# One dense 8192 x 10368 iteration on one core: the order of VectorE's transposes and TensorE's two products within a step

## The chip, the cores and the metric

The kernel runs on one core of a Trainium2 chip. The metric is the device time of one execution in microseconds (us). Engine names follow the profile: PE is TensorE (PEld its weight loads), DVE is VectorE, ACT is ScalarE, POOL is GpSimd, SP is SyncE, which issues most of the DMA transfers.

## The reference, cut to what matters

The input `x` is 32 images of 32 channels of 16 x 16. After a group normalization (`_gn`), a small convolution and a rectifier give the start value of `y`; then five iterations run over one dense matrix `W_exp` of 8192 x 10368 numbers in float32 (about 340 MB):

```python
flat_y = y_pad.reshape(B, -1)          # 32 x 10368
flat_x = x.reshape(B, -1)              # 32 x 8192
def step(fy, _):
    r = flat_x - fy @ W_exp.T          # the first product, 32 x 8192
    e = jnp.sqrt(jnp.sum(r * r))       # one number over all of r
    grad = -(r / e) @ W_exp            # the second product, 32 x 10368
    return (fy - LR * grad, e)
flat_y, energies = jax.lax.scan(step, flat_y, None, length=5)
```

The inner part of the last `flat_y` plus a 1 x 1 convolution of the normalized `x`, plus the unnormalized `x`, is the output. Since `e` only scales the gradient, one pass over the rows of `W_exp` can do both products: for a group of rows it forms that part of `r`, and at once adds that part's share of `r @ W_exp`.

## The kernel before, in words

Each of the five iterations is one pass over `W_exp`. A pass has a head of 128 rows (`HEAD_ROWS`) and then 42 slabs (`SLABS`) of 192 rows (`ROWS`); that is 43 steps (`STEPS`). A slab is stored as four quarters of the 10368 columns on the 128 partitions and comes in six pieces: four main pieces of 1536 KB (each 512 columns of a quarter) and two last ones of 864 and 768 KB. There are two buffers for pieces 1 to 5 (`rest`) and two for piece 0 (`first_piece`).

What one slab S goes through:

- **The turn (VectorE, `turn`, line 420).** The first product needs the slab transposed. VectorE does that in ten chunks of 32 x 32 blocks (8 blocks of columns each, 9 in chunk 8), from the slab into `wT`. There is one `wT` for all slabs, so chunk n waits until TensorE has used chunk n of the slab before (`t_used`), and, where a piece begins, until that piece has landed.
- **The first product (TensorE, `product1`, line 578).** Per block one matmul of a part of `fT` (the turned `y`) with the turned block, summed in a PSUM bank `y_bank`, chunk by chunk as `t_ready` allows. The bank was begun by `minus_x` (line 565), which puts minus `x` there.
- **Copy and fold.** When the last chunk's products are done, ScalarE copies the bank to `y_sb` (line 352), and TensorE folds the four partial sums into one (`fold_y`, line 589, two matmuls).
- **The turn of s (VectorE, `turn_s`, line 456).** The folded result, s (minus r), is transposed from PSUM to `sT`. ScalarE squares and sums it for `e` (line 355).
- **The second product (TensorE, `product2`, line 601, and `product2_last`, line 613).** 96 matmuls with the four main pieces and 24 with the last two, each column width 512, 288 or 256, summed in six PSUM banks over the whole pass. The first raises `main_done`, the second `last_done`; SP waits for these before it loads the slab after next into the same buffer (`load_slab`, line 242).

There is no scheduler: the order on each engine is the order of the code. The steps of slabs 2 to 41 run in a loop of two steps on each engine. Before the change, a step of VectorE is

```python
turn(p, S, 0, b, loads)                # chunk 0 of slab S
turn_s(S - 1, 1 - b, xs_last)          # s of slab S - 1
for n in range(1, CHUNKS):
    turn(p, S, n, b, loads)            # chunks 1 to 9 of slab S
```

and a step of TensorE is: fold of slab S - 1, the first product of chunk 0 of slab S (whose last matmul also waits for `s_ready`), both parts of the second product of slab S - 1, the first product of chunks 1 to 9 of slab S, and `minus_x` for slab S + 1.

At the end of a pass (`pass_end`) there is no next slab to turn at once: s of the last slab is turned right behind the fold, the second product follows, the step size is formed from `e`, the gradient is turned and moved into place and `fT` is updated, with the head of the next pass turned in between. `fill` puts a number of waits that are always fulfilled on TensorE (`FILL`), once before the first matmul and once at the end of each pass but the last.

Of the kernel before, what the change touches and what calls it, by code (L numbers as in the profile page):

```python
# [20 lines left out]
Q = P // QUADS  # L21
# [5 lines left out]
XS = 6  # L27
# [19 lines left out]
PIECE_OF = [0, 0, 1, 1, 2, 2, 3, 3, 4, 5]  # L47
CHUNK_AT = [0, 8, 16, 24, 32, 40, 48, 56, 64, 73, BLOCKS]

FILL = [128, 12, 12, 12, 12]  # L50

# [5 lines left out]
def build(nc, x_in, w_conv_in, w_pieces, w_left, w_right, head_pieces, head_left, head_right, out):  # L59
# [4 lines left out]
    with ExitStack() as ctx:  # L64
# [3 lines left out]
        def sem(name):  # L68
            return ctx.enter_context(nc.semaphore(name))
# [91 lines left out]
        g_zeroed = sem("g_zeroed")  # L161

        landed = [[sem(f"landed{b}_{n}") for n in range(PIECES)] for b in range(BUFS)]
        x_landed = [sem(f"x_landed{b}") for b in range(BUFS)]
        t_ready = sem("t_ready")
        t_used = sem("t_used")
# [35 lines left out]
        @block.sync  # L202
        def _(sp):
            def load_piece(m, p, b, n):
                source = w_pieces[m - 1, n] if n < 4 else (w_left, w_right)[n - 4][m - 1]
                nc.sync.dma_start(piece_of(p, b, n), source).then_inc(landed[b][n], 16)  # L206

            def load_head(p, b):
                for n in range(PIECES):
                    source = head_pieces[0, n] if n < 4 else (head_left, head_right)[n - 4][0]  # L210
                    nc.sync.dma_start(piece_of(p, b, n, HEAD_XS), source).then_inc(landed[b][n], 16)

            for k in range(QUADS):
                sp.dma_start(x_raw[k * C:(k + 1) * C].rearrange("p (i s) -> p i s", s=HW), x_images[k]
                             ).then_inc(x_loaded, 16)
            load_head(0, 0)
            sp.wait_ge(xn_flattened, 1)
            for k in range(QUADS):
                sp.dma_start(xn_images[k], xn_flat[k * C:(k + 1) * C].rearrange("p (i s) -> p i s", s=HW)
                             ).then_inc(xn_stored, 16)  # L220
            for h in range(2):
                sp.wait_ge(conv_relu, QUADS + 2 * h)
                if h == 1:
                    sp.wait_ge(relu_dve, 2)
                for r in range(QUADS):
                    sp.dma_start(f_images[r, h], f0_pad[r * C:(r + 1) * C, h::2]).then_inc(f0_stored, 16)
            sp.wait_ge(f0_stored, 16 * 2 * QUADS)
            for part in range(2):
                cols = slice(0, 2 * BANK) if part == 0 else slice(2 * BANK, QUARTER)
                for q in range(QUADS):  # L230
                    sp.dma_start(f0_rows[q * Q:(q + 1) * Q, cols], f_quarters[q][:, cols]).then_inc(f0_loaded[part], 16)
            sp.wait_ge(res_done, QUADS)
            for k in range(QUADS):
                sp.dma_start(res_images[k], x_raw[k * C:(k + 1) * C].rearrange("p (i s) -> p i s", s=HW)
                             ).then_inc(res_stored, 16)


            load_piece(1, 0, 1, 0)
            sp.wait_ge(f_ready, 6)
            sp.wait_ge(xn_stored, 16 * QUADS)  # L240

            def load_slab(m, S, p, b):

                sp.wait_ge(main_done, S - 1)
                for n in range(4):
                    load_piece(m, p, b, n)
                sp.wait_ge(last_done, S - 1)
                for n in range(4, PIECES):
                    load_piece(m, p, b, n)

            for p in range(PASSES):
                first, b = p * STEPS, p % 2
                if p > 0:

                    sp.wait_ge(main_done, first - 1)
                    sp.wait_ge(last_done, first - 1)
                    load_head(p, b)
                    load_piece(1, p, 1 - b, 0)

                    sp.wait_ge(main_done, first)  # L260
                for n in range(1, 4):
                    load_piece(1, p, 1 - b, n)
                if p > 0:
                    sp.wait_ge(last_done, first)
                for n in range(4, PIECES):
                    load_piece(1, p, 1 - b, n)
                if p == 0:
                    sp.wait_ge(res_stored, 16 * QUADS)
                load_piece(2, p, b, 0)

                sp.wait_ge(main_done, first + 1)
                for n in range(1, 3):
                    load_piece(2, p, b, n)
                sp.wait_ge(last_done, first + 1)
                for n in range(3, PIECES):
                    load_piece(2, p, b, n)
                load_slab(3, first + 3, p, 1 - b)
                with sp.Fori(0, SLABS // 2 - 2) as i:
                    for j in range(2):
                        load_slab(i * 2 + (4 + j), i * 2 + (first + 4 + j), p, (b + j) % 2)  # L280
                load_slab(SLABS, first + SLABS, p, b)

            sp.wait_ge(main_done, PASSES * STEPS - 1)
            sp.wait_ge(last_done, PASSES * STEPS - 1)
            for q in range(QUADS):
                sp.dma_start(res_end[q * Q:(q + 1) * Q], res_quarters[q]).then_inc(res_back, 16)
            sp.wait_ge(summed, 1)
            for q in range(QUADS):
                sp.dma_start(out_quarters[q], result[q * Q:(q + 1) * Q]).then_inc(out_stored, 16)
            sp.wait_ge(out_stored, 16 * QUADS)  # L290
# [80 lines left out]
        def _(dve):  # L371
# [34 lines left out]
                                            gn_pair[:, e, 0:1], gn_sd[:, 4, e:e + 1],  # L406
                                            ALU.subtract, ALU.mult).then_inc(xn_done, 1)

            def turn(p, S, n, b, loads, xs=XS, free=False):

                piece = PIECE_OF[n]
                if STARTS[piece] == CHUNK_AT[n] * Q:
                    dve.wait_ge(landed[b][piece], loads * 16)
                if not free:

                    dve.wait_ge(t_used, S * CHUNKS + (n + 1 - CHUNKS))  # L416
                at, blocks = CHUNK_AT[n] - STARTS[piece] // Q, CHUNK_AT[n + 1] - CHUNK_AT[n]
                to = chunk_of_wT(n, xs).rearrange("p (i x d) -> p x i d", x=xs, d=Q)
                of = piece_of(p, b, piece, xs).rearrange("p (x i a) -> p x i a", x=xs, a=Q)[:, :, at:at + blocks]
                nc.vector.transpose(to, of).then_inc(t_ready, 1)  # L420

            for n in range(EARLY):
                turn(0, 0, n, 0, 1, HEAD_XS, free=True)


            dve.wait_ge(borders, 2)
# [28 lines left out]
                dve.wait_ge(y_folded, S + 1)  # L455
                nc.vector.transpose(sT[:, 0:cols], y_bank[b][:, 0:cols]).then_inc(s_ready, 1)  # L456

            def step(p, S, b, loads, xs_last=XS):
                turn(p, S, 0, b, loads)
                turn_s(S - 1, 1 - b, xs_last)  # L460
                for n in range(1, CHUNKS):
                    turn(p, S, n, b, loads)

            def pass_end(p):
                last, final, b = p * STEPS + SLABS, p == PASSES - 1, p % 2
# [2 lines left out]
                def turn_after(*chunks):  # L468
                    if not final:
                        for n in chunks:  # L470
                            turn(p + 1, after, n, 1 - b, after // 2 + 1, HEAD_XS)

                turn_s(last, b)
                turn_after(0, 1)
# [32 lines left out]

            for p in range(PASSES):
                first = p * STEPS
                step(p, first + 1, 1 - p % 2, (first + 1) // 2 + 1, HEAD_XS)  # L510
                with dve.Fori(0, SLABS // 2 - 1) as i:
                    for j in range(2):
                        step(p, i * 2 + (first + 2 + j), (p + j) % 2, i + ((first + 2 + j) // 2 + 1))
                step(p, first + SLABS, p % 2, (first + SLABS) // 2 + 1)
                pass_end(p)

            dve.wait_ge(f_ready, (PASSES + 1) * 6)
# [8 lines left out]
        def _(pe):  # L526
# [38 lines left out]
                nc.tensor.matmul(y_bank[b][0:B, 0:xs * Q], minus_fold[:, :], x_rows[:, b, 0:xs * Q],  # L565
                                 start=True, stop=False)

            def product1(S, n, b, xs=XS, with_s=False):

                rows = xs * Q  # L570
                y, turned = y_bank[b][:, 0:rows], chunk_of_wT(n, xs)
                pe.wait_ge(t_ready, S * CHUNKS + (n + 1))
                for block in range(CHUNK_AT[n], CHUNK_AT[n + 1]):
                    k, i = block % QUADS, block - CHUNK_AT[n]
                    if with_s and block == CHUNK_AT[n + 1] - 1:

                        pe.wait_ge(s_ready, S)
                    done = nc.tensor.matmul(y[k * B:(k + 1) * B], fT[:, block * B:(block + 1) * B],  # L578
                                            turned[:, i * rows:(i + 1) * rows],
                                            start=(0 < block < QUADS), stop=(BLOCKS - block <= QUADS))  # L580
                done.then_inc(t_used, 1)
# [37 lines left out]
            def step(p, S, b, loads_of_next, xs_last=XS, xs_next=XS, first=False):  # L619

                fold_y(S - 1, 1 - b, xs_last)
                product1(S, 0, b, with_s=True)
                product2(p, 1 - b, xs_last, first)
                product2_last(p, 1 - b, xs_last, first)
                for n in range(1, CHUNKS):
                    product1(S, n, b)
                if xs_next:
                    minus_x(S + 1, 1 - b, loads_of_next, xs_next)
# [96 lines left out]
```

## Time and profile before

| | |
|---|---|
| time, three runs | 4158.37 us median (4155.64 to 4158.63) |
| the profiled execution | 4153.76 us |
| its span, first to last instruction | 4152.0 us |
| PE busy | 3955.8 us (95%) |
| DVE busy | 3810.3 us (92%) |
| ACT busy | 210.9 us (5%) |
| bytes moved by DMA | 1713.55 MB, 413 GB/s over the span |
| granted TensorE clock | 0.997 of full speed |

Busy time is the sum of the instructions' times on an engine. TensorE's matmuls are pipelined and their ends are modelled, so its 95% is not a statement that it has no room. Three things are near their full time at once here (TensorE, VectorE and the DMA engines), so the shares of the page cannot tell which one sets the time; for that one step has to be read instruction by instruction.

### The profile page before, as it was taken

How to read it: one execution, taken by the hardware profiler on the slowest of the kernel's cores; microseconds unless marked ns; L12 is line 12 of the kernel's file. 1: busy time of each engine (PE TensorE's matmuls, PEld its weight loads, DVE VectorE, ACT ScalarE, POOL GpSimd, SP SyncE). 2: the span in 40 equal slices, each digit the busy share in tenths (PEclk: the TensorE clock that was granted, in tenths of full speed). 3: DMA queues.
4: the chain of work that ended last, by engine and by line, in shares of the span. 5: the costliest groups of instructions: out<-in, count | busy, mean ns of one | idle time of the engine just before them, and what ended most of it. 6: DMA issues, size and time to landing. Idle time of an engine off the chain costs nothing.

```text
span 4152.0 us, 190196 instructions
## 1 busy us (share of the span) xinstructions
PE 3955.8 (95%) x88180; PEld 2539.9 (61%) x88180; DVE 3810.3 (92%) x2486; ACT 210.9 (5%) x661; POOL 7.3 (0%) x13
## 2 busy tenths in 40 slices
PE   6999999999999999999999999999999999999998
PEld 4666666656666666566666665666666566666665
DVE  6999999999999999999999999999999899999997
ACT  0000000000000000000000000000000000000000
POOL 0000000000000000000000000000000000000000
PEclk9999999999999999999999999999999999999999
DMA  8999999999999999999999999999999999999997
GB/s 308 418 423 422 423 422 423 422 392 422 423 422 423 422 423 423 388 423 423 423 422 423 422 410 385 422 422 423 422 423 423 413 399 422 423 422 423 422 423 296
DMA packets 201550, 1713.55 MB, mean 413 GB/s; under 512 B 24720, under 2 KB 35824, under 8 KB 91120
## 3 DMA queue, kind: packets, MB, share of 16 engines
q1 hardware_dynamic: 190944, 1706.68, 98.8%
q10 hardware_dynamic: 10512, 5.42, 0.5%
q8 instruction: 84, 1.38, 0.1%
q14 instruction: 10, 0.08, 0.0%
HBM read 1707.52 MB, written 4.47 MB: 412 GB/s over the span
## 4 chain that ended last, share of the span: by engine, by line
PE 44%; DMA 42%; DVE 10%; issue 2%; SPq 1%; DVEq 0%; ACT 0%
DMA slab<-w_pieces 42%; PE bank L601 33%; DVE wT L420 9%; PE bank L578 8%; PE bank L613 2%; PE bank L589 1%; SPq L206 0%; DVE fT L491 0%; PE bank L549 0%; DVEq L416 0%; ACT y_sb L352 0%; DMA slab<-x 0%; PE bank L653 0%; DVE wT L480 0%; DMA slab<-f_scratch 0%
## 5 line engine op out<-in xcount | busy, mean ns | idle before, releaser
L420 DVE STREAM_TRANSPOSE wT<-slab 128x1536 f32<-128x1536 f32 (+2 forms) x2150 | 3670.3, 1755 | 258.5 <-DMA slab<-w_pieces 256.7
L578 PE MATMUL bank<-wT,fT 128*32 128x192 f32 (+1 forms) x34830 | 1617.9, 327 | 115.2 <-DVE wT L420 101.2
L578 PEld LDWEIGHTS bank<-wT,fT 128*32 128x32 f32 x34830 | 1124.1, 110 | 606.1 <-DVE wT L420 233.2
L601 PE MATMUL bank<-slab,sT 32*32 32x512 f32 x40960 | 1417.5, 597 | 12.1 <-issue 8.7
L601 PEld LDWEIGHTS bank<-slab,sT 32*32 32x32 f32 x40960 | 757.5, 103 | 543.1 <-issue 274.7
L613 PE MATMUL bank<-slab,sT 64*64 64x256 f32 (+1 forms) x10240 | 668.8, 394 | 1.8 <-issue 1.8
L613 PEld LDWEIGHTS bank<-slab,sT 64*64 64x64 f32 x10240 | 460.1, 133 | 277.0 <-issue 178.6
L352 ACT ACTIVATE y_sb<-bank 128x192 f32<-128x192 f32 (+1 forms) x215 | 70.9, 330 | 3465.4 <-PE bank L578 3465.4
L589 PE MATMUL bank<-y_sb,fold_to 128*128 128x192 f32 (+1 forms) x860 | 196.3, 351 | 26.6 <-ACT y_sb L352 1.3
L589 PEld LDWEIGHTS bank<-y_sb,fold_to 128*128 128x128 f32 x860 | 133.3, 189 | 106.8 <-ACT y_sb L352 106.8
L456 DVE STREAM_TRANSPOSE sT<-bank 128x384 f32<-128x384 f32 (+1 forms) x215 | 117.1, 545 | 33.5 <-PE bank L589 33.5
L355 ACT ACTIVATE squares<-sT 128x384 f32<-128x384 f32 (+1 forms) x215 | 112.3, 523 | 387.7 <-DVE sT L456 387.7
L565 PE MATMUL bank<-x_rows,minus_fold 128*32 128x192 f32 (+1 forms) x430 | 104.5, 325 | 1.2 <-DVE bank L443 1.2
L565 PEld LDWEIGHTS bank<-x_rows,minus_fold 128*32 128x32 f32 x430 | 47.2, 110 | 24.0 <-issue 2.1
L355 ACT ACTIVATION_READ_ACCUMULATOR squares<-sT (+1 forms) x215 | 40.4, 188 | 0.0
L491 DVE SCALAR_TENSOR_TENSOR fT<-bank,e_col,fT 128x512 f32<-128x512 f32 (+2 forms) x30 | 18.2, 650 | 7.8 <-PE bank L653 7.8
L549 PE MATMUL bank<-wT,squares 32*32 32x256 f32 x576 | 15.0, 457 | 7.7 <-issue 4.1
L480 DVE STREAM_TRANSPOSE wT<-bank 128x512 f32<-128x512 f32 x20 | 12.5, 680 | 6.7 <-PE bank L601 6.7
L549 PEld LDWEIGHTS bank<-wT,squares 32*32 32x32 f32 x576 | 10.9, 114 | 11.4 <-issue 9.6
L535 PE MATMUL bank<-gn_mv,slab 128*128 128x16 f32 x2 | 0.6, 368 | 15.6 <-issue 15.6
L430 DVE TENSOR_SCALAR wT<-bank 128x256 f32<-128x256 f32 x2 | 0.8, 422 | 11.3 <-PE bank L549 11.3
L535 PEld LDWEIGHTS bank<-gn_mv,slab 128*128 128x128 f32 x2 | 0.5, 309 | 15.5 <-issue 15.5
(49 smaller groups left out, 65.2 us busy)
## 6 DMA issues: line engine op xcount, KB each, us to landing
slab<-w_pieces SPq DMA_DIRECT2D x840, 1536.0 KB, 12.7
slab<-w_left SPq DMA_DIRECT2D x210, 864.0 KB, 19.5
slab<-w_right SPq DMA_DIRECT2D x210, 768.0 KB, 20.9
slab<-head_pieces SPq DMA_DIRECT2D x20, 1024.0 KB, 10.0
x_rows<-xn_scratch ACTq DMA_DIRECT2D x210, 24.0 KB, 5.4
slab<-head_left SPq DMA_DIRECT2D x5, 576.0 KB, 13.2
slab<-head_right SPq DMA_DIRECT2D x5, 512.0 KB, 14.0
f_scratch<-wT SPq DMA_DIRECT2D x8, 162.0 KB, 2.7
```

Source lines behind the costliest of these rows:

```text
L352: nc.scalar.activation(y_sb[:, 0:xs * Q], y_bank[b][:, 0:xs * Q], ACT.Copy).then_inc(y_copied, 1)
L355: nc.scalar.activation(squares[:, 0:xs * 2 * B], sT[:, 0:xs * 2 * B], ACT.Square, accum_out=energy[:, bass.ds(m, 1)]).then_inc(squared, 1)
L420: nc.vector.transpose(to, of).then_inc(t_ready, 1)
L456: nc.vector.transpose(sT[:, 0:cols], y_bank[b][:, 0:cols]).then_inc(s_ready, 1)
L480: nc.vector.transpose(gT[:, q * BANK:(q + 1) * BANK], g_bank[q][:, :]).then_inc(g_turned, 1)
L491: nc.vector.scalar_tensor_tensor(here, g_bank[n][:, 0:cols], e_col[:, 3:4], here, ALU.mult, ALU.add).then_inc(f_ready, 1)
L549: last = nc.tensor.matmul(banks[4 * h + k][r * C:(r + 1) * C, 0:HW], w_conv[rows, t, :], padded[rows, 2 * r + h, kh:kh + H, kw:kw + H], st ...
L565: nc.tensor.matmul(y_bank[b][0:B, 0:xs * Q], minus_fold[:, :], x_rows[:, b, 0:xs * Q], start=True, stop=False)
L578: done = nc.tensor.matmul(y[k * B:(k + 1) * B], fT[:, block * B:(block + 1) * B], turned[:, i * rows:(i + 1) * rows], start=(0 < block < Q ...
L589: last = nc.tensor.matmul(to[:, half], fold_to[:, half].rearrange("p q b -> p (q b)"), y_sb[:, 0:xs * Q], start=True, stop=True)
L601: last = nc.tensor.matmul(g_bank[q][n * B:(n + 1) * B, :], sT[rows, at:at + B], piece_of(p, b, n, xs)[rows, x * BANK:(x + 1) * BANK], star ...
L613: last = nc.tensor.matmul(g_bank[4 + pair][2 * h * B:2 * (h + 1) * B, 0:HALVES[h]], sT[rows, 2 * x * B:2 * (x + 1) * B], piece_of(p, b, 4 ...
```

## The change

On VectorE, s of slab S - 1 is turned ahead of all ten chunks of slab S, where before chunk 0 stood ahead of it. On TensorE, the second product of slab S - 1 stands right behind the fold of slab S - 1 (with a wait for `s_ready` in front of it), and the first product of all ten chunks of slab S follows; before, chunk 0's product stood between the fold and the second product. Piece 0 of a slab gets semaphores of its own, one for each `first_piece` buffer and one for the head. The lengths in `FILL` are changed, and each step of TensorE gets one more wait that is always fulfilled. No matmul, transpose or transfer is added or removed.

```diff
-FILL = [128, 12, 12, 12, 12]
+FILL = [120, 10, 10, 10, 10]
...
-                nc.sync.dma_start(piece_of(p, b, n), source).then_inc(landed[b][n], 16)
+                nc.sync.dma_start(piece_of(p, b, n), source).then_inc(landed[b][n] if n else first_landed[(b - p) % 2], 16)
...
                 piece = PIECE_OF[n]
-                if STARTS[piece] == CHUNK_AT[n] * Q:
+                if n == 0:
+                    dve.wait_ge(head_landed if xs == HEAD_XS else first_landed[(b - p) % 2], firsts * 16)
+                elif STARTS[piece] == CHUNK_AT[n] * Q:
                     dve.wait_ge(landed[b][piece], loads * 16)
...
-            def step(p, S, b, loads, xs_last=XS):
-                turn(p, S, 0, b, loads)
+            def step(p, S, b, loads, firsts, xs_last=XS):
                 turn_s(S - 1, 1 - b, xs_last)
-                for n in range(1, CHUNKS):
-                    turn(p, S, n, b, loads)
+                for n in range(CHUNKS):
+                    turn(p, S, n, b, loads, firsts=firsts)
...
                 for block in range(CHUNK_AT[n], CHUNK_AT[n + 1]):
                     k, i = block % QUADS, block - CHUNK_AT[n]
-                    if with_s and block == CHUNK_AT[n + 1] - 1:
-
-                        pe.wait_ge(s_ready, S)
...
                 fold_y(S - 1, 1 - b, xs_last)
-                product1(S, 0, b, with_s=True)
+
+                pe.wait_ge(consts, 1)
+                pe.wait_ge(s_ready, S)
                 product2(p, 1 - b, xs_last, first)
                 product2_last(p, 1 - b, xs_last, first)
-                for n in range(1, CHUNKS):
+                for n in range(CHUNKS):
                     product1(S, n, b)
```

VectorE inside the loop over the slabs, before the change: the first step of the loop, from its start to its second chunk. The row that writes `sT` is the turn of s; those that write `wT` are chunks of the slab.

```order
L511 ISA
L416 ISA
L420 STREAM_TRANSPOSE wT<-slab 128x6x8x32
L456 STREAM_TRANSPOSE sT<-bank 128x384
L416 REGISTER_ALU
L420 STREAM_TRANSPOSE wT<-slab 128x6x8x32
```

The same place after the change, from the end of the first step of the loop (its chunks 8 and 9) to the second step's second chunk:

```order
L425 STREAM_TRANSPOSE wT<-slab 128x6x9x32
L425 STREAM_TRANSPOSE wT<-slab 128x6x8x32
L460 REGISTER_ALU
L461 STREAM_TRANSPOSE sT<-bank 128x384
L421 ISA
L425 STREAM_TRANSPOSE wT<-slab 128x6x8x32
L421 REGISTER_ALU
L425 STREAM_TRANSPOSE wT<-slab 128x6x8x32
```

Between the last chunk of one slab (the row behind the 9-block chunk) and the turn of that slab's s no transpose of the next slab stands any more.

TensorE inside its loop, before: the fold (the row that reads `y_sb`), the eight matmuls of chunk 0, the 96 of the main second product and the first of its last part.

```order
L586 REGISTER_ALU
L589 MATMUL bank<-y_sb,fold_to 128x6x32 x2
L572 ISA
L578 MATMUL bank<-wT,fT 32x192 x8
L601 MATMUL bank<-slab,sT 32x512 x96
L613 MATMUL bank<-slab,sT 64x288 x2
```

The same place after the change, from chunk 9 of the slab before (the last row that reads `wT,fT`) over `minus_x` to the second product:

```order
L580 MATMUL bank<-wT,fT 32x192 x9
L577 REGISTER_ALU
L580 MATMUL bank<-wT,fT 32x192 x8
L569 ISA
L570 MATMUL bank<-x_rows,minus_fold 32x192
L588 REGISTER_ALU
L591 MATMUL bank<-y_sb,fold_to 128x6x32 x2
L603 MATMUL bank<-slab,sT 32x512 x96
L615 MATMUL bank<-slab,sT 64x288 x2
```

The eight matmuls of chunk 0 have left the place between the fold and the second product; they stand ahead of the other nine chunks, behind `product2_last`.

## Rows read from the trace of the kernel before

**Rows 1.** The page's DMA issues: count, KB each, median us to landing.

```profile
slab<-w_pieces SPq DMA_DIRECT2D x840, 1536.0 KB, 12.7
slab<-w_left SPq DMA_DIRECT2D x210, 864.0 KB, 19.5
slab<-w_right SPq DMA_DIRECT2D x210, 768.0 KB, 20.9
```

**Rows 2.** Stretches: from:to, length, busy us (count) by engine, PEclk, DMA share, GB/s.

```profile
63.00:66.00 3.00, 3.00 (x60) 1.10 (x68) 2.95 (x3) 0.06 (x1) 0.00 (x0) 0.50 0.98 418
870.00:882.00 12.00, 9.24 (x236) 6.09 (x237) 10.64 (x14) 0.79 (x3) 0.00 (x0) 1.00 1.01 423
1000.00:1640.00 640.00, 618.91 (x13810) 399.17 (x13804) 596.57 (x373) 32.27 (x102) 0.00 (x0) 1.00 1.01 423
```

**Rows 3.** Chain of waits, 2024 to 2037: start us, length us, what.

```profile
2024.38 9.24 DMA slab<-w_pieces
...
2033.76 1.79 DVE wT L420
...
2035.59 0.98 PE bank L578 x16
```

**Rows 4.** One step in time: start, us, engine, instruction, count, [idle before <-releaser].

```profile
2007.19 6.96 DVE L420 STREAM_TRANSPOSE wT<-slab 128x1536 f32<-128x1536 f32 x4 [0.28 <-DMA slab<-w_pieces]
...
2014.20 0.86 PE L578 MATMUL bank<-wT,fT 128*32 128x192 f32 x16 [0.21 <-DVE wT L420]
...
2014.88 1.78 DVE L420 STREAM_TRANSPOSE wT<-slab 128x1536 f32<-128x1536 f32 x1 [0.74 <-DMA slab<-w_pieces]
...
2015.12 0.33 ACT L352 ACTIVATE y_sb<-bank 128x192 f32<-128x192 f32 x1 [16.16 <-PE bank L578]
...
2015.51 0.92 PE L589 MATMUL bank<-y_sb,fold_to 128*128 128x192 f32 x4
2016.58 0.54 DVE L456 STREAM_TRANSPOSE sT<-bank 128x384 f32<-128x384 f32 x1
...
2017.62 6.58 PE L601 MATMUL bank<-slab,sT 32*32 32x512 f32 x192
...
2027.18 5.71 PE L578 MATMUL bank<-wT,fT 128*32 128x192 f32 x130
...
2035.46 0.54 DVE L456 STREAM_TRANSPOSE sT<-bank 128x384 f32<-128x384 f32 x1
```

**Rows 5.** TensorE in time at the end of pass 1 (columns as in rows 4).

```profile
859.27 6.57 PE L601 MATMUL bank<-slab,sT 32*32 32x512 f32 x192 [0.68 <-DVE sT L456]
...
876.27 2.39 PE L578 MATMUL bank<-wT,fT 128*32 128x128 f32 x79 [1.46 <-issue]
```

**Rows 6.** VectorE in time, end of pass 1 and start of pass 2.

```profile
858.63 0.58 DVE L456 STREAM_TRANSPOSE sT<-bank 128x384 f32<-128x384 f32 x1 [2.34 <-PE bank L589]
...
880.82 0.45 DVE L456 STREAM_TRANSPOSE sT<-bank 128x256 f32<-128x256 f32 x1 [0.27 <-PE bank L589]
881.20 16.87 DVE L420 STREAM_TRANSPOSE wT<-slab 128x1536 f32<-128x1536 f32 x10
899.00 0.58 DVE L456 STREAM_TRANSPOSE sT<-bank 128x384 f32<-128x384 f32 x1 [0.93 <-PE bank L589]
899.50 16.87 DVE L420 STREAM_TRANSPOSE wT<-slab 128x1536 f32<-128x1536 f32 x10
```

**Rows 7.** VectorE at the ends of passes 2, 3 and 5.

```profile
1673.12 0.58 DVE L456 STREAM_TRANSPOSE sT<-bank 128x384 f32<-128x384 f32 x1 [2.32 <-PE bank L589]
...
2490.00 0.58 DVE L456 STREAM_TRANSPOSE sT<-bank 128x384 f32<-128x384 f32 x1 [3.21 <-PE bank L589]
...
4124.33 0.58 DVE L456 STREAM_TRANSPOSE sT<-bank 128x384 f32<-128x384 f32 x1 [2.32 <-PE bank L589]
```

**Rows 8.** VectorE, turn of s of slab 1 in pass 1.

```profile
81.69 0.54 DVE L456 STREAM_TRANSPOSE sT<-bank 128x384 f32<-128x384 f32 x1
```

More of the change, by code:

```diff
@@ L163, in build @@
         landed = [[sem(f"landed{b}_{n}") for n in range(PIECES)] for b in range(BUFS)]
+        first_landed = [sem(f"first_landed{m}") for m in range(2)]
+        head_landed = sem("head_landed")
         x_landed = [sem(f"x_landed{b}") for b in range(BUFS)]
@@ L210, in load_head @@
                     source = head_pieces[0, n] if n < 4 else (head_left, head_right)[n - 4][0]
-                    nc.sync.dma_start(piece_of(p, b, n, HEAD_XS), source).then_inc(landed[b][n], 16)
+                    nc.sync.dma_start(piece_of(p, b, n, HEAD_XS), source).then_inc(landed[b][n] if n else head_landed, 16)
             for k in range(QUADS):
@@ L407, in _, with turn @@
                                             ALU.subtract, ALU.mult).then_inc(xn_done, 1)
-            def turn(p, S, n, b, loads, xs=XS, free=False):
+            def turn(p, S, n, b, loads, xs=XS, free=False, firsts=None):
                 piece = PIECE_OF[n]
-                if STARTS[piece] == CHUNK_AT[n] * Q:
+                if n == 0:
+                    dve.wait_ge(head_landed if xs == HEAD_XS else first_landed[(b - p) % 2], firsts * 16)
+                elif STARTS[piece] == CHUNK_AT[n] * Q:
                     dve.wait_ge(landed[b][piece], loads * 16)
@@ L422, in _ @@
             for n in range(EARLY):
-                turn(0, 0, n, 0, 1, HEAD_XS, free=True)
+                turn(0, 0, n, 0, 1, HEAD_XS, free=True, firsts=1)
             dve.wait_ge(borders, 2)
@@ L470, in turn_after @@
                         for n in chunks:
-                            turn(p + 1, after, n, 1 - b, after // 2 + 1, HEAD_XS)
+                            turn(p + 1, after, n, 1 - b, after // 2 + 1, HEAD_XS, firsts=p + 2)
                 turn_s(last, b)
@@ L509, in _ @@
                 first = p * STEPS
-                step(p, first + 1, 1 - p % 2, (first + 1) // 2 + 1, HEAD_XS)
+                step(p, first + 1, 1 - p % 2, (first + 1) // 2 + 1, p * (SLABS // 2) + 1, HEAD_XS)
                 with dve.Fori(0, SLABS // 2 - 1) as i:
                     for j in range(2):
-                        step(p, i * 2 + (first + 2 + j), (p + j) % 2, i + ((first + 2 + j) // 2 + 1))
-                step(p, first + SLABS, p % 2, (first + SLABS) // 2 + 1)
+                        step(p, i * 2 + (first + 2 + j), (p + j) % 2, i + ((first + 2 + j) // 2 + 1),
+                             i + (p * (SLABS // 2) + 1 + j))
+                step(p, first + SLABS, p % 2, (first + SLABS) // 2 + 1, (p + 1) * (SLABS // 2))
                 pass_end(p)
@@ L566, in minus_x, with product1 @@
                                  start=True, stop=False)
-            def product1(S, n, b, xs=XS, with_s=False):
+            def product1(S, n, b, xs=XS):
                 rows = xs * Q
```

## The prediction

> **What bounds the kernel now.** I read the page first, then a stretch in the middle of a pass, then the chain of waits, then one step instruction by instruction, then the ends of the passes. The page leaves three candidates. The stretch from 1000 to 1640 us [rows 2] shows why: VectorE is busy 596.57 of 640 us, TensorE 618.91 by modelled ends, and the DMA engines are busy all the time (share 1.01) at 423 GB/s. One slab is four pieces of 1536 KB, one of 864 and one of 768 [rows 1], together 7776 KB or 7.963 MB; at 423 GB/s that is 18.83 us. A step takes 18.88 us (from one turn of s at 2016.58 to the next at 2035.46 [rows 4]). So the stream of the weights sets the step, and what is to be seen in the step is that VectorE waits for a landing again and again: 0.28 us ahead of chunk 6 and 0.74 us ahead of chunk 0 [rows 4]. The chain of waits says the same: a transfer of 9.24 us, then chunk 0's turn, then chunk 0's products [rows 3]. A transfer that one piece's bytes fill for only 3.7 us (1.573 MB at 423 GB/s) lasts 9.24 us because others stand ahead of it.
>
> VectorE is close behind. Its ten chunks take 16.87 us end to end where nothing holds them (two such rows in [rows 6]), and a turn of s 0.50 us more (899.00 to 899.50 [rows 6]): 17.37 us of the 18.88. That leaves 1.5 us, and the question is what the new order does to these 1.5 us.
>
> **What the order does now.** Chunk 9 of a slab is turned by 2014.15 (2007.19 + 6.96 [rows 4]). Its products run from 2014.20 for 0.86 us, ScalarE copies from 2015.12 for 0.33 us, TensorE folds from 2015.51 for 0.92 us, to 2016.43; the turn of s begins at 2016.58. In this stretch VectorE turns chunk 0 of the next slab (2014.88 to 2016.66). So 2.3 us of chain from VectorE over TensorE, ScalarE and TensorE back to VectorE are covered by 1.78 us of a transpose and 0.74 us in which its piece had not landed.
>
> **The change, part by part.**
>
> *VectorE: s ahead of chunk 0.* Now nothing stands between chunk 9 of a slab and the turn of its s, and that turn cannot begin before the fold. VectorE, ScalarE and TensorE form a ring: chunk 9, its products, copy, fold, turn of s, ten chunks, chunk 9 again. The trace of before has this very order at the end of each pass, where there is no chunk 0 of a slab to turn. There VectorE waits for the fold 2.34 us at the end of pass 1 [rows 6] and 2.32, 3.21 and 2.32 us at three others [rows 7]; pass 4 is like 2 and 5. The step just read would give 2.28 us to the end of the fold and some 0.04 more. I take 2.34. The ring is then 0.50 + 16.87 + 2.34 = 19.71 us a slab, against 18.88 now. The cover, chunk 0's 1.78 us, is gone and nothing takes its place.
>
> *TensorE: second product at once, all ten chunks behind.* Behind the fold it now waits for s. At the end of pass 1 it began the second product at 859.27, 0.64 us behind the start of the turn of s at 858.63 [rows 5, 6]. From the second product's start to the next first product are 9.56 us (2017.62 to 2027.18 [rows 4]). Chunks 1 to 8 are 65 blocks (two records each) in 5.71 us, so chunks 0 to 8, 73 blocks, take 6.41. TensorE would have finished chunk 8 at 0.64 + 9.56 + 6.41 = 16.61 us behind the start of the turn of s, and chunk 9 is turned at 17.37. TensorE waits there for 0.76 us; so VectorE's ring sets the step, and TensorE on its own would need 18.95.
>
> *What becomes of the start that is earlier.* Main second product and `main_done` come about 0.4 us earlier behind the turn of s (0.64 us instead of 2017.62 - 2016.58 = 1.04 [rows 4]), and so does SP's issue for the slab after next; nothing is queued differently on SP. The transfer needs 18.83 of 19.71 us. Piece 0 is issued 0.64 + 6.57 = 7.2 us behind the start of a turn of s, and is wanted 19.71 + 0.50 = 20.2 us behind it: 13.0 us later, where it took 9.24 even with others ahead of it [rows 3], and 12.7 is the median of all pieces [rows 1]. The next pieces come every 3.7 us and are wanted every 3.3 (two chunks), so even piece 3, three pieces on, would have lost only 1.2 us of that. The waits of VectorE for landings in the loop go to nothing, and what is late next is the fold.
>
> *The new semaphores, the one more wait on TensorE, the shorter FILL.* The extra register work for `first_landed` stands behind the turn of s, which waits 2.3 us and then runs 0.5: hidden, and at the worst one register step of VectorE's queue, well under 0.1 us a step, where that cover fails. The fulfilled wait on TensorE stands ahead of a wait of 0.64 us: hidden. The fills, 16 + 4 x 4 waits fewer, I take as 0; what they can do is shift where TensorE's instructions stand, and the rows that bound this are stalls of "issue" such as 1.46 us at 876.27 [rows 5], one or two a pass: between -7 and +7 us in all.
>
> **The sum.** Pass 1: the first slab waits for its first landings and its order of events stays, so s of slab 1 is turned at 81.69 [rows 8] as before. Then 41 rings to s of slab 42: 41 x 19.71 = 808.1, at 889.8 instead of 858.63 [rows 6], 31.2 us more. Passes 2 to 5: from s of the last slab to s of the head 880.82 - 858.63 = 22.19 us, where no order changes; then one ring with the narrower s of the head, 0.38 (880.82 to 881.20 [rows 6]) + 16.87 + 2.34 = 19.59; then 41 x 19.71 = 808.1. That is 849.9 us, against (4124.33 - 858.63) / 4 = 816.4 now [rows 6, 7]: 33.5 us more, four times 133.9. The end behind the last turn of s stays. Together 31.2 + 133.9 = 165.1 on the profiled execution's 4153.76 us: 4318.9. The median of the runs is 4.61 us above that execution, so I forecast 4323 us.
>
> Ends of this case alone: each 0.1 us of the ring is 20.5 us (205 rings). A chain of 2.28 us and a saving at the fills give 4323 - 12 - 7, about 4304. Chunks that begin 0.1 us later behind s, a slack of TensorE that is 0.1 us short in a step with a stall, and a loss at the fills give some 4365. Its own range is 4300 to 4368.
>
> **The rivals.**
>
> *TensorE's stalls get into the ring.* One fold of five came 0.87 us later (3.21 against 2.34 [rows 7]), and in straight code TensorE halts for up to 1.46 us [rows 5]. TensorE has 0.76 us to spare ahead of chunk 9, but none behind it. If a stall like that fell behind chunk 9 in each step of the loop, it would cost 0.87 x 205 = 178 us: 4501. Against it: inside the loop the stretch 2014.15 to 2016.43 [rows 4] holds no such halt. Chance 0.06.
>
> *The stream stays the bound (the other side).* The chain of waits runs over `main_done` and piece 0's transfer. If the ring were below 18.83 us, the earlier `main_done` would keep the DMA engines full and the step would be the transfer's 18.83, about 0.05 less than now: 4158 - 205 x 0.05, about 4148. It decides from a chain of 18.83 - 17.37 = 1.46 us on; all rows have 2.28 or more, with products of 0.86, a copy of 0.33 and a fold of 0.92 us that alone are 2.11. Chance 0.03. A rule speaks for it: the Trainium skill ("Perfetto Trace Analysis", Identifying the Most-Contended Engine) calls the engine with the highest use the one to improve first, and the DMA engines have it here; by that rule a change that moves no bytes would leave the time about where it is. The step in time speaks against it, since the order makes a ring that is longer than the transfer.
>
> *The clock.* TensorE now stands still at two places of a step (0.64 and 0.76 us). In the stretch 63 to 66 us, in the first second product of the run, the granted clock is 0.50, its lower level of 1.2 GHz, and 60 records of the second product take 3.00 us, 50 ns each, against 6.57 / 192 = 34 ns at the full 2.4 GHz [rows 2, 5]. At that rate the second product's main part would take 3.0 us more in each step, 2.3 above the slack, 205 x 2.3 = 470 us: 4793. The Trainium skill ("TensorE: Matmul & The Clock Gate", What's actually happening) has the low clock as the resting state that activity lifts. Against it here: the stretch from 870 to 882 us, with a halt of TensorE of 1.46 us in it, keeps 1.00 [rows 2, 5]. Chance 0.02.
>
> **How the numbers follow.** The forecast's case has 0.89. About 0.2%, 8 us, is what a measurement of this kernel can tell from no change. Faster by more than that is the lower half of the second rival, 0.01; within it 0.02; slower 0.97. The range holds most of the first case and a little for stalls in some steps: 4298 to 4372.
>
> **What would show it.** In the loop of the changed kernel: a turn of s every 19.7 us; ahead of each an idle time of VectorE of about 2.3 us released by the fold; no idle of VectorE for landings; ten chunks in 16.9 us behind it; TensorE idle for some 0.65 us ahead of the second product and for 0.7 to 0.8 us ahead of chunk 9; a DMA share near 0.95 and some 404 GB/s (7.963 MB in 19.71 us). The chain of waits would lead over transposes, with the transfer gone from it. The forecast is wrong if the turns of s stand 18.9 us apart, if VectorE still waits for landings in the loop, or if TensorE reaches chunk 9 later than VectorE.

## The result and the profile after

The changed kernel takes 4323.28 us (median of four runs, 4322.13 to 4324.28) against 4157.01 us for the kernel before (four runs; the median in the table of before is that of the first three): a ratio of 1.0402, 95% interval 1.0389 to 1.0415, so slower by 4.0%. Its profiled execution took 4324.28 us with a span of 4321.0 us.

The page of the changed kernel, busy time by engine and the chain that ended last; the busy lines answer to the table of before (TensorE 3955.8, VectorE 3810.3):

```profile
PE 3933.4 (91%) x88180; PEld 2541.7 (59%) x88180; DVE 3765.0 (87%) x2486; ACT 210.6 (5%) x661; POOL 7.3 (0%) x13
...
DVE 35%; DMA 26%; PE 24%; issue 12%; SPq 2%; ACT 1%; DVEq 1%
...
L425 DVE STREAM_TRANSPOSE wT<-slab 128x1536 f32<-128x1536 f32 (+2 forms) x2150 | 3603.3, 1746 | 2.3 <-DMA slab<-w_pieces 2.3
...
L461 DVE STREAM_TRANSPOSE sT<-bank 128x384 f32<-128x384 f32 (+1 forms) x215 | 124.8, 580 | 505.8 <-PE bank L591 505.8
```

TensorE and VectorE are busy for a smaller share of the time than before. What changed is in the two lower lines: VectorE waits for landed pieces only 2.3 us in the whole run, and for the fold (line 591) 505.8 us, in all 215 steps. Before, the landings cost VectorE 256.7 us and the fold 33.5 us, in 30 steps; the same two lines of the page of before:

```profile
L420 DVE STREAM_TRANSPOSE wT<-slab 128x1536 f32<-128x1536 f32 (+2 forms) x2150 | 3670.3, 1755 | 258.5 <-DMA slab<-w_pieces 256.7
...
L456 DVE STREAM_TRANSPOSE sT<-bank 128x384 f32<-128x384 f32 (+1 forms) x215 | 117.1, 545 | 33.5 <-PE bank L589 33.5
```

One step of the changed kernel in time; it answers to [rows 4] (start, us, engine, instruction, [idle before <-releaser]):

```profile
2008.00 6.66 PE L580 MATMUL bank<-wT,fT 128*32 128x192 f32 x146
...
2015.16 0.86 PE L580 MATMUL bank<-wT,fT 128*32 128x192 f32 x16 [0.50 <-DVE wT L425]
...
2016.08 0.33 ACT L354 ACTIVATE y_sb<-bank 128x192 f32<-128x192 f32 x1 [17.03 <-PE bank L580]
...
2016.47 0.92 PE L591 MATMUL bank<-y_sb,fold_to 128*128 128x192 f32 x4
2017.42 0.58 DVE L461 STREAM_TRANSPOSE sT<-bank 128x384 f32<-128x384 f32 x1 [2.32 <-PE bank L591]
2017.93 16.88 DVE L425 STREAM_TRANSPOSE wT<-slab 128x1536 f32<-128x1536 f32 x10
...
2018.15 6.57 PE L603 MATMUL bank<-slab,sT 32*32 32x512 f32 x192 [0.77 <-DVE sT L461]
...
2037.12 0.58 DVE L461 STREAM_TRANSPOSE sT<-bank 128x384 f32<-128x384 f32 x1 [2.32 <-PE bank L591]
```

Read it from VectorE's three rows: s is turned at 2017.42, ten chunks run without a gap from 2017.93 for 16.88 us, then VectorE is idle for 2.32 us until the fold, and s of the next slab is turned at 2037.12, 19.70 us later. In the 2.32 us stand chunk 9's products (0.86), the copy (0.33) and the fold (0.92).

The stretch that answers to the last row of [rows 2]:

```profile
1000.00:1640.00 640.00, 591.42 (x13220) 382.85 (x13212) 563.53 (x358) 30.64 (x97) 0.00 (x0) 1.00 1.00 406
```

The granted clock is 1.00 and the transfers run at 406 GB/s, less than the 423 of before. The DMA share still reads 1.00.

VectorE at the end of pass 1, answering to [rows 6]:

```profile
887.87 0.58 DVE L461 STREAM_TRANSPOSE sT<-bank 128x384 f32<-128x384 f32 x1 [3.45 <-PE bank L591]
...
909.91 0.45 DVE L461 STREAM_TRANSPOSE sT<-bank 128x256 f32<-128x256 f32 x1 [1.93 <-PE bank L591]
910.29 16.87 DVE L425 STREAM_TRANSPOSE wT<-slab 128x1536 f32<-128x1536 f32 x10
929.48 0.58 DVE L461 STREAM_TRANSPOSE sT<-bank 128x384 f32<-128x384 f32 x1 [2.32 <-PE bank L591]
```

### The profile page after: what moved, and what is told of

Read it like the earlier page. It is cut to its first block, busy times and chain, and to the rows that moved or that the text cites. A ratio compares the mean times of both kernels' runs of the same rounds, so it can differ in the third digit from the quotient of the medians.

```text
span 4321.0 us, 190750 instructions
## 1 busy us (share of the span) xinstructions
PE 3933.4 (91%) x88180; PEld 2541.7 (59%) x88180; DVE 3765.0 (87%) x2486; ACT 210.6 (5%) x661; POOL 7.3 (0%) x13
## 4 chain that ended last, share of the span: by engine, by line
DVE 35%; DMA 26%; PE 24%; issue 12%; SPq 2%; ACT 1%; DVEq 1%
DVE wT L425 32%; DMA slab<-w_pieces 26%; PE bank L603 15%; PE bank L580 4%; PE bank L591 3%; SPq L208 2%; DVE sT L461 1%; PE bank L615 1%; ACT y_sb L354 1%; DVEq L421 0%; DVE fT L495 0%; PE bank L554 0%; DMA slab<-x 0%; PE bank L657 0%; DVE wT L484 0%
## 5 line engine op out<-in xcount | busy, mean ns | idle before, releaser
L425 DVE STREAM_TRANSPOSE wT<-slab 128x1536 f32<-128x1536 f32 (+2 forms) x2150 | 3603.3, 1746 | 2.3 <-DMA slab<-w_pieces 2.3
L580 PE MATMUL bank<-wT,fT 128*32 128x192 f32 (+1 forms) x34830 | 1589.8, 327 | 143.1 <-DVE wT L425 112.4
L580 PEld LDWEIGHTS bank<-wT,fT 128*32 128x32 f32 x34830 | 1101.8, 110 | 647.6 <-DVE wT L425 282.2
L603 PEld LDWEIGHTS bank<-slab,sT 32*32 32x32 f32 x40960 | 783.0, 103 | 665.7 <-issue 405.7
L461 DVE STREAM_TRANSPOSE sT<-bank 128x384 f32<-128x384 f32 (+1 forms) x215 | 124.8, 580 | 505.8 <-PE bank L591 505.8
```

Source lines behind the costliest of these rows:

```text
L603: last = nc.tensor.matmul(g_bank[q][n * B:(n + 1) * B, :], sT[rows, at:at + B], piece_of(p, b, n, xs)[rows, x * BANK:(x + 1) * BANK], star ...
```

## The experiments

Theory: VectorE, TensorE and ScalarE form a ring (turn of s, ten chunks, chunk 9's products, copy, fold), 19.7 us long, and nothing else sets the step. Rivals: TensorE's new order is what costs; or busy time or transfers set the step, and the ring is only what is seen beside it. In the diffs, a line that is only "..." stands for lines left out.

**One half of the change undone: VectorE's order.**

```diff
+                turn(p, S, 0, b, loads, firsts=firsts)
                 turn_s(S - 1, 1 - b, xs_last)
-                for n in range(CHUNKS):
+                for n in range(1, CHUNKS):
                     turn(p, S, n, b, loads, firsts=firsts)
```

> VectorE has its old order again (chunk 0 ahead of the turn of s), TensorE keeps the new one. Ring theory: chunk 0 covers the chain over copy and fold again, so the ring of VectorE is gone; what is left is TensorE's own step, 0.64 + 9.56 + 6.41 us to chunk 8 and the chain behind chunk 9, 18.95 us, or the transfer's 18.83. About 4158 + 205 x 0.07 = 4172 us, between 4150 and 4190. Rival (TensorE's new order, with its wait for s and no chunk 0 under it, is what costs): stays near 4323 us.

Measured: 4160.35 us, ratio to before 1.0006 (0.9996 to 1.0016): no difference. VectorE and TensorE in time:

```profile
2018.30 6.57 PE L604 MATMUL bank<-slab,sT 32*32 32x512 f32 x192 [0.85 <-DVE sT L461]
...
2034.80 1.78 DVE L425 STREAM_TRANSPOSE wT<-slab 128x1536 f32<-128x1536 f32 x1 [0.74 <-DMA slab<-w_pieces]
2036.50 0.54 DVE L461 STREAM_TRANSPOSE sT<-bank 128x384 f32<-128x384 f32 x1
...
2037.19 6.57 PE L604 MATMUL bank<-slab,sT 32*32 32x512 f32 x192 [0.85 <-DVE sT L461]
```

The waits for landings are back (0.74 us), and the step is 18.89 us. TensorE's new order, with its own wait of 0.85 us for s in each step, costs nothing, and neither do the new semaphores and the shorter fills, which this run keeps. The whole loss hangs on chunk 0's place on VectorE.

**The other half undone: TensorE's order.**

```diff
...
+                    if with_s and block == CHUNK_AT[n + 1] - 1:
+                        pe.wait_ge(s_ready, S)
...
                 pe.wait_ge(consts, 1)
-                pe.wait_ge(s_ready, S)
+                product1(S, 0, b, with_s=True)
                 product2(p, 1 - b, xs_last, first)
                 product2_last(p, 1 - b, xs_last, first)
-                for n in range(CHUNKS):
+                for n in range(1, CHUNKS):
```

> TensorE has its old order again (chunk 0's first product between the fold and the second product), VectorE keeps the new one. Ring theory: VectorE's ring of 19.71 us stays a lower bound, and TensorE's second product now waits for chunk 0's turn: 0.50 + 1.74 us behind the start of the turn of s, then chunk 0's products 0.75, 9.56 to the next first product, 5.7 for chunks 1 to 8: chunk 8 is done at 18.2 us, where chunk 9 is turned at 17.4. So the ring closes over TensorE and grows by 0.8 us: 4323 + 205 x 0.8 = 4487 us, between 4450 and 4510. Rival (the two orders are independent, VectorE's alone sets the time): 4323 us. Rival (TensorE's order is what costs): back at 4158 us.

Measured: 4840.46 us (ratio 1.1647), 330 us above the range of the theory. The trace shows two things that the theory does not hold. TensorE in time, in pass 5:

```profile
4205.29 0.49 PE L570 MATMUL bank<-x_rows,minus_fold 128*32 128x192 f32 x2
...
4217.57 1.44 PE L593 MATMUL bank<-y_sb,fold_to 128*128 128x192 f32 x4 [11.79 <-issue]
...
4240.20 0.92 PE L593 MATMUL bank<-y_sb,fold_to 128*128 128x192 f32 x4
```

Ahead of the fold at 4217.57 TensorE stands still for 11.79 us and waits for nothing that the profile shows; ahead of the next step's, at 4240.20, it does not. It is once in each turn of the loop (two steps), at the place where the loop jumps back, and in pass 5 alone. The second thing is the clock, shown in the section on the hardware. So the time of this run does not tell the theories apart; the next run does.

**The same, with TensorE's code in another place.** The loop of pass 5 begins at TensorE's instruction 9492 in the changed kernel, counted in the built program, and at 9484 in the run just told. The last entry of the fill puts it back:

```diff
-FILL = [120, 10, 10, 10, 10]
+FILL = [120, 10, 10, 10, 18]
...
```

> TensorE's old order with VectorE's new one once more, with 8 waits more in the fill ahead of pass 5, so that TensorE's loop of that pass begins at the same instruction number (9492) as in the changed kernel, instead of 9484. In the run without them TensorE halted for some 11.5 us in each turn of pass 5's loop (two steps), and in passes 1 to 4 the steps were 20.5 to 20.7 us. Theory (ring over TensorE, plus halts from where the code of that loop stands): the halts go, 20 loop turns x 11.5 = 230 us, and some slow-clock steps with them: between 4470 and 4540 us, with steps of 20.5 to 20.7 us in all passes. Rival (the halts belong to the order or to the low clock): stays near 4840 us.

Measured: 4524.56 us (ratio 1.0885, 1.0867 to 1.0903). The halts in the loop of pass 5 are gone with eight instructions that do nothing. A step in pass 2:

```profile
1015.30 0.58 DVE L461 STREAM_TRANSPOSE sT<-bank 128x384 f32<-128x384 f32 x1 [3.46 <-PE bank L593]
...
1017.60 0.86 PE L582 MATMUL bank<-wT,fT 128*32 128x192 f32 x16 [2.34 <-DVE wT L425]
1018.38 6.58 PE L605 MATMUL bank<-slab,sT 32*32 32x512 f32 x192
...
1027.95 6.36 PE L582 MATMUL bank<-wT,fT 128*32 128x192 f32 x146
...
1035.69 0.58 DVE L461 STREAM_TRANSPOSE sT<-bank 128x384 f32<-128x384 f32 x1 [3.01 <-PE bank L593]
1036.20 15.22 DVE L425 STREAM_TRANSPOSE wT<-slab 128x1536 f32<-128x1536 f32 x9
...
```

TensorE waits 2.34 us for chunk 0, and VectorE then waits 3.01 us for the fold instead of 2.32: the ring closes over TensorE and is 1035.69 - 1015.30 = 20.39 us. With 205 rings that is 4323 + 205 x 0.69 = 4464; the other 60 us lie in 38 of these rings, which took 20.8 to 23.4 us. One cause of a long ring is a low clock: the second product at 1222.95 us took 8.73 us, and the granted clock was 0.50 from 1222.0 to 1224.5. So TensorE's half of the change is no cost at all: with VectorE's new order it saves 201 us (4524.6 to 4323.3).

**One member of the ring made longer.**

```diff
+        y_twice = sb("y_twice", [P, ROWS])
...
+                nc.scalar.activation(y_twice[:, 0:xs * Q], y_bank[b][:, 0:xs * Q], ACT.Copy)
                 nc.scalar.activation(y_sb[:, 0:xs * Q], y_bank[b][:, 0:xs * Q], ACT.Copy).then_inc(y_copied, 1)
```

> The changed kernel, with ScalarE copying the bank of y twice in each step, first to a tile that nobody reads. ScalarE is busy 5% of the time. Ring theory: the copy is a member of the ring, so each step grows by one copy, 0.2 to 0.33 us by the copy's 0.33 us: 205 x that is 41 to 68, so 4364 to 4391 us. Rival (the step is set by VectorE's busy time, by TensorE's busy time or by the transfers): ScalarE has room, so 4323 us, at most 4330.

Measured: 4370.78 us, 47.5 us above the changed kernel. VectorE in time:

```profile
2022.56 0.58 DVE L463 STREAM_TRANSPOSE sT<-bank 128x384 f32<-128x384 f32 x1 [2.54 <-PE bank L593]
...
2042.48 0.58 DVE L463 STREAM_TRANSPOSE sT<-bank 128x384 f32<-128x384 f32 x1 [2.54 <-PE bank L593]
```

The wait for the fold is 2.54 us instead of 2.32, and 205 x 0.22 = 45 us. An engine that is busy 5% of the time stands on the path that sets the step.

**The same copy in the kernel before.**

> The kernel before, with the same second copy in each step. Ring theory: in the old order chunk 0's 1.78 us and the landing wait of 0.74 cover the chain of 2.3 us, so at most what exceeds TensorE's waits of 0.15 to 0.21 us shows: 0 to 0.15 us a step, 4158 to 4185 us. Rival (every step has the copy on its path in either order): 41 to 68 us more, 4199 to 4226 us.

Measured: 4161.9 us, ratio to before 1.0011 (1.0001 to 1.0020), 3.5 us. In the old order the same 0.22 us is hidden under chunk 0 and the landing; the turn of s follows chunk 0 without a wait:

```profile
2035.36 1.78 DVE L422 STREAM_TRANSPOSE wT<-slab 128x1536 f32<-128x1536 f32 x1 [0.77 <-DMA slab<-w_pieces]
2037.14 0.58 DVE L458 STREAM_TRANSPOSE sT<-bank 128x384 f32<-128x384 f32 x1
```

**One member of the ring made shorter.** Chunk 9, of 8 blocks, becomes two chunks of 4:

```diff
-CHUNKS = 10
-PIECE_OF = [0, 0, 1, 1, 2, 2, 3, 3, 4, 5]
-CHUNK_AT = [0, 8, 16, 24, 32, 40, 48, 56, 64, 73, BLOCKS]
+CHUNKS = 11
+PIECE_OF = [0, 0, 1, 1, 2, 2, 3, 3, 4, 5, 5]
+CHUNK_AT = [0, 8, 16, 24, 32, 40, 48, 56, 64, 73, 77, BLOCKS]
...
-                turn_after(9)
+                turn_after(9, 10)
```

> The changed kernel with chunk 9 (8 blocks) cut into two of 4 blocks, so that there are eleven chunks. VectorE gets one more instruction a step, some 0.06 to 0.08 us by the difference of a chunk's pace (1.66) and its 1536 columns. Ring theory: behind the last turn only 4 blocks' products are left, 0.35 us less, so the ring is 0.27 us shorter: 4323 - 55 = 4268 us, between 4255 and 4285. Rival (VectorE's busy time is what counts): 0.06 to 0.08 us a step more, about 4337 us.

Measured: 4269.65 us (ratio 1.0278, 1.0261 to 1.0295), 53.6 us faster than the changed kernel with one VectorE instruction more in each step:

```profile
2014.36 0.58 DVE L461 STREAM_TRANSPOSE sT<-bank 128x384 f32<-128x384 f32 x1 [1.99 <-PE bank L591]
...
2033.80 0.58 DVE L461 STREAM_TRANSPOSE sT<-bank 128x384 f32<-128x384 f32 x1 [1.99 <-PE bank L591]
2034.30 11.70 DVE L425 STREAM_TRANSPOSE wT<-slab 128x1536 f32<-128x1536 f32 x7
```

The turns take 16.93 us instead of 16.88, the wait for the fold 1.99 us instead of 2.32; from 2014.36 to 2033.80 the ring is 19.44 us.

**Fewer bytes, in the kernel after and in the one before.** Both leave out half of piece 3 of each slab, but for slabs 1 and 2 of pass 1.

```diff
+                to = piece_of(p, b, n)
+                if n == 3 and not (p == 0 and isinstance(m, int) and m <= 2):
+                    source, to = source[:, 0:XS * BANK // 2], to[:, 0:XS * BANK // 2]
...
```

> The changed kernel, which loads only half of piece 3 of each slab but slabs 1 and 2 of pass 1 (the other half keeps old numbers): 7008 KB a slab instead of 7776, at 423 GB/s 17.0 us instead of 18.8. Ring theory: transfers do not take part in the ring of 19.7 us, so 4323 us, within 8. Rival (the engines are busy with transfers in every slice of the profile, and the chain of waits holds 26% of transfers, so the stream still sets the time): up to a tenth less, 3900 to 4290 us.

> The kernel before with the same half of piece 3 left out. Theory (the stream sets the step of 18.88 us and the engines would need less): the step falls to what TensorE needs, some 18.4 us where no landing was waited for in the loop: 4158 - 205 x 0.47 = 4062 us, between 4040 and 4100. Rival (TensorE or VectorE sets the step of before, and transfers only fill the time): 4158 us, within 10.

Measured: the changed kernel 4324.56 us, as with all bytes; the kernel before 4059.2 us, ratio 0.977 (0.9754 to 0.9787). The same stretch of the changed kernel with fewer bytes:

```profile
1000.00:1640.00 640.00, 592.03 (x13230) 383.31 (x13224) 563.71 (x357) 30.64 (x97) 0.00 (x0) 1.00 0.91 366
```

Ten per cent of the traffic is gone (366 GB/s instead of 406) and the DMA share is 0.91 instead of 1.00; the busy times of the engines differ by 0.6 us or less. In the kernel before, with fewer bytes, two steps of VectorE:

```profile
2006.42 0.58 DVE L459 STREAM_TRANSPOSE sT<-bank 128x384 f32<-128x384 f32 x1 [1.01 <-PE bank L592]
2006.93 16.87 DVE L423 STREAM_TRANSPOSE wT<-slab 128x1536 f32<-128x1536 f32 x10
2024.81 0.58 DVE L459 STREAM_TRANSPOSE sT<-bank 128x384 f32<-128x384 f32 x1 [1.01 <-PE bank L592]
```

The step falls to 18.39 us: 0.49 us of each step of before were the stream's. VectorE now waits 1.01 us for the fold in these steps, while no idle time stands ahead of TensorE's rows, but for some 0.3 us that a weight load of chunk 0 waits for s. So the next limit is TensorE's chain.

**The fills.** The changed kernel with the fills of before:

```diff
-FILL = [120, 10, 10, 10, 10]
+FILL = [128, 12, 12, 12, 12]
```

> The changed kernel with the fill of before (128, 12, 12, 12, 12 pairs of waits). The prediction took the shorter fills as 0, with bounds of 7 us each way. Theory (they shift only where TensorE's code stands): 4316 to 4330 us; a small part may show at the start, where the changed kernel's convolution ended 1.9 us earlier than before's: then about 4325 us. Rival (alignment of the loop's code matters in each step): over 4330 us.

Measured: 4325.04 us, 1.8 us above the changed kernel. And the changed kernel with the loop of pass 5 beginning at 9484:

```diff
-FILL = [120, 10, 10, 10, 10]
+FILL = [120, 10, 10, 10, 2]
```

> The changed kernel with 8 waits fewer in the fill ahead of pass 5, so that TensorE's loop of that pass begins at instruction 9484, as in the run in which it halted. Theory (where the loop's code stands makes TensorE halt once in each of its 20 turns): 20 x 10 to 12 us more than 4323, so 4520 to 4570 us. Rival (as the prediction had it: fills cost nothing, bounds of 7 us): 4316 to 4330 us.

Measured: 4599.64 us (ratio 1.1072, 1.1053 to 1.109), 276 us above the changed kernel, more than the theory's 200 to 240. TensorE in time, and the wait in the whole run:

```profile
4223.16 0.49 PE L570 MATMUL bank<-x_rows,minus_fold 128*32 128x192 f32 x2
...
4234.22 1.44 PE L591 MATMUL bank<-y_sb,fold_to 128*128 128x192 f32 x4 [10.57 <-issue]
...
4236.43 8.92 PE L603 MATMUL bank<-slab,sT 32*32 32x512 f32 x192 [0.77 <-DVE sT L461]
```

```profile
PE bank L591 <- issue: 206.3, 19, 11.7
```

19 halts, 206.3 us: one for each jump back of a loop of 20 turns. The rest of the 276 us comes behind them. The second product takes 8.92 us instead of 6.57, at a granted clock of 0.72 in the mean from 4236 to 4246 us. And in about half of the turns a shorter halt, of 2.7 to 3.0 us, stands inside the next step's second product: in the whole run TensorE waits there for nothing that the profile shows 33.9 us in 19 halts, against 8.9 us in 9 in the changed kernel.

## Why the prediction was right, and where it was not

- **What bounds the kernel before** (the stream, 18.83 us a slab, with 1.5 us left around VectorE's 17.37): the stream is shown. Without a tenth of the bytes the step falls to 18.39 us; with them it is 18.88. But the room behind it was 0.49 us and not 1.5, as TensorE's chain came next and not VectorE.
- **The ring.** The term was 0.50 + 16.87 + 2.34 = 19.71 us. Measured: 0.51 + 16.88 + 2.32, and 19.71 as the mean of the 38 rings from 98.3 to 847.3 us. Lengthening a member by 0.22 us costs 47.5 us, shortening one gives 53.6 us back, and taking bytes away gives nothing. The 2.34 us came from the ends of the passes, where the trace of before already had this order [rows 6, 7].
- **TensorE's slack** was 0.76 us ahead of chunk 9. It is there in two parts: 0.50 us in the row ahead of chunk 9, and 0.25 us inside the row of chunks 0 to 8 (6.66 us instead of the 6.41 reckoned). The second product begins 0.73 us behind the start of the turn of s (2017.42 to 2018.15) instead of 0.64, and chunk 9's products 17.44 us behind it instead of 17.37; these two differences nearly cancel.
- **The start of pass 1** missed. The prediction kept s of slab 1 at 81.69 us [rows 8]; it came at 78.64. The order of events there did not stay: s of the head no longer waits behind chunk 0's landing, and the start of the program is earlier. Whether the shorter first fill has a part in it is open: s of slab 1 came between 78.59 and 81.67 us in eight kernels with the new first fill, and between 79.61 and 81.94 in four with that of before.
- **The ends of the passes** missed by 1.5 us each. From s of slab 42 in pass 1 (887.87) to the last (4293.40) a pass is 851.4 us, not 849.9. In each pass, two rings of the 41 are longer than the others. One near the start is so by 0.4 to 1.5 us. The other is the last: the fold behind slab 42 came with waits of 3.45, 3.31, 2.47, 3.18 and 2.78 us in the five passes, where 2.34 was taken for all; the 3.21 of one pass end [rows 7] had been set aside as a rival's. And in two of the four passes the way from there to s of the head took 1.1 us more than the 22.19 of the sum.
- **The fills at 0, with bounds of 7 us.** For this change the value held: 1.8 us with the old fills. But 7 us is no bound on what a fill can do: eight instructions fewer ahead of pass 5 cost 276 us. The step failed in its reason. I took the halts of 1.46 us in straight code [rows 5] as the nearest rows, while the cost sits at a loop's jump back and comes anew in each turn; no row of the trace of before shows it.
- **Misses that cancel.** The sum was 4318.9 us for the profiled execution, which took 4324.28, 5.4 us more. The start gave 3.1 us back; the rings of pass 1 cost 1.1 and the four ends of passes 5.9; and 1.5 us more than before lie outside the span (3.28 instead of 1.76). The median agrees with the forecast to 0.3 us by luck: 4.6 us were added because the execution profiled before was faster than its median, and the one profiled now was the slowest of its four.
- **The rivals.** TensorE's halts: not in each step of this build, but real, as the moved loop shows. The stream as the bound: no. The Trainium skill ("Perfetto Trace Analysis", Identifying the Most-Contended Engine) says to improve the engine with the highest use first. The DMA engines had it here, and by that rule a change that moves no bytes would have left the time about alone. The measured 4.0% decides against it, and the ring was made of engines of 87%, 91% and 5%. The clock: not here, with waits of 0.77 and 0.50 us at a granted clock of 1.00.
- **What would show it.** All signs came but three. TensorE's idle time ahead of chunk 9 reads 0.50 us and not 0.7 to 0.8, as the rest stands inside the row before it. The DMA share was to fall to 0.95: the rate fell as reckoned (406 GB/s, reckoned 404), the share stayed at 1.00. And the chain that ended last was to lose the transfers: it still has 26% of them, against 42% before. A tenth fewer bytes changed neither the time nor the ring, so neither the share nor the chain could tell that the stream no longer bound the step.

## What to carry to other kernels

When an order on one engine is changed, follow the shortest way out of that engine and back into it, add it up, and ask what stands on the engine in the meantime; here a transpose of 1.78 us hid a chain of 2.3 us over two other engines, and taking it out of that place cost 4%. Look for a place in the old trace where the new order already stands, such as the last step of a pass: its rows give the price to a few hundredths of a microsecond. And where a loop of an engine is long, eight instructions ahead of it can cost more than the change itself, so compare orders only between builds in which no halt sits at the jump back; the packets of the instruction queue, told below, give such a halt away.

## What the runs showed of the hardware

**The place of a loop's code.** A loop of TensorE of some 840 instructions (a matmul counted with its weight load) halted 10.1 to 12.2 us at its jump back when it began at instruction 9484 of the program, and did not when it began at 9492, in two different orders of the work. The trace shows what goes with these halts: the line of the instruction queue (packets, MB, share of the 16 DMA engines) for the changed kernel with the moved loop, and for the changed kernel itself.

```profile
q8 instruction: 255, 4.18, 0.4%
...
q8 instruction: 84, 1.38, 0.1%
```

The run with TensorE's old order, which halted too, has 255 packets as well; all the others have 84. The 171 more are nine for each of the 19 halts, of 16 KB each. Three of the nine lie in the halt from 4223.65 to 4234.22 us, while the changed kernel has none at all between 3600 and 4250 us. The Trainium skill ("Runtime: NRT & Kernel Launch", Instruction fetch mechanics) says that a taken branch whose target is not among the instructions at hand makes the engine fetch them by a transfer before it goes on. The traces agree: the halt is at the jump, once a turn, and transfers of instructions come with it. Why the loop's code is fetched anew from the one place and not from the other, and what sets the length of the halt, no run here shows.

**The clock after a halt.** In the run with TensorE's old order and VectorE's new one, TensorE halted for 2.33 us ahead of chunk 0 in each step. Stretches of one such step (columns as in [rows 2]):

```profile
2008.30:2010.50 2.20, 0.00 (x0) 0.00 (x0) 2.20 (x3) 0.62 (x2) 0.00 (x0) 0.87 1.01 430
2010.50:2012.00 1.50, 1.42 (x16) 0.60 (x16) 1.50 (x2) 0.00 (x0) 0.00 (x0) 0.50 1.05 425
...
2016.00:2018.00 2.00, 2.00 (x70) 1.25 (x63) 2.00 (x2) 0.00 (x0) 0.00 (x0) 0.81 1.03 431
2018.00:2024.00 6.00, 6.00 (x147) 3.91 (x122) 6.00 (x5) 0.00 (x0) 0.00 (x0) 1.00 0.39 132
```

During the halt the granted clock falls to 0.50, the lower level of 1.2 GHz, and is back at 1.00 some 6 us behind its end; the main second product took 8.71 us in this step. In other steps the same halt of 2.34 us left the second product at 6.58 us, as at the full clock. Waits of 0.77 and 0.50 us in the changed kernel left it at 1.00. This is the third rival's mechanism in a kernel other than the changed one; the main second product took 2.1 us longer in the step shown, where the prediction reckoned 3.0.

**The DMA share.** It read 1.01 at 423 GB/s, 1.00 at 406 and 0.91 at 366. Near 1 it did not tell a kernel that waits for its transfers from one that does not; VectorE's waits for landings did (256.7 us before, 2.3 us after).
